# Attention: each batch's weighing of the values one place later, and the normalising of batches 1 and 3 ahead of the low halves around them

### What is the reference?

```python
q = jnp.einsum('bsh,dh->bsd', x, q_w).reshape(b, s, NH, QHD)[..., :NOPE]   # b = 4, s = 256, NH = 16, NOPE = 128
kv = jnp.einsum('bsh,dh->bsd', x, kv_w)
...
scores = jnp.einsum('bqnd,bknd->bnqk', q, k) * scale
scores = jnp.where(causal, scores, -1000000000.0)
p = jax.nn.softmax(scores, axis=-1)
attn = jnp.einsum('bnqk,bknd->bqnd', p, v).reshape(b, s, NH * VD)
attn_out = jnp.einsum('bsd,hd->bsh', attn, o_w)
```

### What was edited?

In the steps with fill units, all three lists change. TensorE: the weighing of batch 0 moves behind batch 3's scores and batch 1's transposes, the weighings of batches 1 and 2 move behind the transposes of batches 2 and 3. ScalarE: the high halves of the weighed values move in the same way. VectorE: their low halves too; batch 1 is normalised at the head of the step, and batch 3 directly behind batch 2. The last head, which has no fill units, keeps its order. No instruction is added or taken away.

```diff
@@ tensor, step
             scores(n + 2, j, 2)
             turn(n, 0)
             fill(1)
-            weigh(n, j, 0)
             scores(n + 3, j, 3)
             turn(n + 1, 1)
+            weigh(n, j, 0)
             fill(2)
+            turn(n + 2, 2)
             weigh(n + 1, j, 1)
-            turn(n + 2, 2)
             fill(3)
+            turn(n + 3, 3)
             weigh(n + 2, j, 2)
-            turn(n + 3, 3)
             fill(4)
@@ scalar, step
             exps(n + 2, 2)
             fill(1)
-            high_o(n, j, 0)
             high_p(n + 1, 1)
             exps(n + 3, 3)
+            high_o(n, j, 0)
             fill(2)
+            high_p(n + 2, 2)
             high_o(n + 1, j, 1)
-            high_p(n + 2, 2)
             pack(j, g * 16 + 32)
             fill(3)
+            high_p(n + 3, 3)
             high_o(n + 2, j, 2)
-            high_p(n + 3, 3)
             fill(4)
@@ vector, step
+            normalize(n + 1, 1)
             maxes(n + 2, 2)
             fill(0)
             low_p(n, 0)
-            normalize(n + 1, 1)
             fill(1)
-            low_o(n, j, 0)
             maxes(n + 3, 3)
             low_p(n + 1, 1)
             normalize(n + 2, 2)
+            normalize(n + 3, 3)
+            low_o(n, j, 0)
             fill(2)
+            low_p(n + 2, 2)
             low_o(n + 1, j, 1)
-            low_p(n + 2, 2)
-            normalize(n + 3, 3)
             fill(3)
+            low_p(n + 3, 3)
             low_o(n + 2, j, 2)
-            low_p(n + 3, 3)
             fill(4)
```

### What did one profiled run look like?

The page is one execution under the profiler, slowest core; times in us unless marked ns, Lnnn a source line. Parts: engine busy times, 40 slices in busy tenths (PEclk is TensorE's granted clock), DMA queues, the critical chain, the costliest instruction groups (busy, mean ns, idle before and its releaser), DMA issues. The chain is left out here.

```text
span 838.7 us, 11966 instructions
## 1 busy us (share of the span) xinstructions
PE 753.9 (90%) x3972; PEld 562.7 (67%) x3972; DVE 612.3 (73%) x1235; ACT 452.2 (54%) x953; POOL 326.1 (39%) x183
## 2 busy tenths in 40 slices
PE   6985788788869999999999999997788999999996
PEld 2432233334424689898898889987566889898985
DVE  3688999999998777857874776686475373737376
ACT  3696655666646266736763774576543252525151
POOL 9007999898868731111120211112252030303030
PEclk9996999999999999999999999999889999999999
DMA  8000000000000301000010010000125452525201
GB/s 295 20 1 1 0 1 0 0 1 0 0 1 0 102 1 51 26 27 26 27 41 11 25 50 26 20 20 20 57 75 132 142 161 60 157 62 160 59 0 50
DMA packets 14458, 39.98 MB, mean 48 GB/s; under 512 B 2368, under 2 KB 3904, under 8 KB 14288
## 3 DMA queue, kind: packets, MB, share of 16 engines
q1 hardware_dynamic: 14416, 39.46, 15.5%
HBM read 38.34 MB, written 1.11 MB: 47 GB/s over the span
## 5 line engine op out<-in xcount | busy, mean ns | idle before, releaser
L307 POOL TENSOR_TENSOR m_ring<-m_du,m_b_sb 128x1024 f32<-128x1024 f32 x64 | 149.6, 2358 | 66.7 <-DVE m_du L703 46.2
L730 DVE TENSOR_TENSOR_SCAN m_ring<-ps,m_ring 128x1024 f32<-128x1024 f32 x64 | 145.3, 2281 | 4.5 <-POOL m_ring L307 2.8
L998 POOL TENSOR_TENSOR a_wl<-raw,a_wh 128x1024 fp32r<-128x1024 f32 x16 | 39.9, 2496 | 246.2 <-ACT a_wh L1184 246.2
L420 PE MATMUL ps<-m_ring,ident 128*128 128x512 f32 x256 | 128.7, 618 | 0.0
L1505 POOL TENSOR_TENSOR e_wl<-raw,e_wh 128x512 fp32r<-128x512 f32 (+1 forms) x55 | 57.3, 1047 | 161.0 <-ACT e_wh L1610 85.8
L599 ACT ACTIVATE ps<-m_delta,m_negA 128x510 f32<-128x510 f32 x128 | 82.6, 682 | 6.3 <-DVE m_ring L730 4.2
L854 PE MATMUL ps<-e_rms_hi,e_wh 128*128 128x512 f32 x200 | 79.7, 398 | 4.7 <-ACT e_sg L1623 3.2
L420 PEld LDWEIGHTS ps<-m_ring,ident 128*128 128x128 f32 x256 | 50.8, 199 | 43.7 <-issue 41.0
L855 PE MATMUL ps<-e_rms_lo,e_wh 128*128 128x512 f32 x200 | 79.6, 398 | 0.0
L856 PE MATMUL ps<-e_rms_hi,e_wl 128*128 128x512 f32 x200 | 79.3, 396 | 0.0
L550 ACT ACTIVATE m_b_sb<-ps 128x512 f32<-128x512 f32 x64 | 38.0, 594 | 64.2 <-PE ps L364 64.1
(11 more groups left out here) (198 smaller groups left out, 2052.6 us busy)
## 6 DMA issues: line engine op xcount, KB each, us to landing
raw<-in_expert_w SPq DMA_DIRECT2D x30, 384.0 KB, 3.5
raw<-in_attn_w SPq DMA_DIRECT2D x20, 512.0 KB, 3.3
e_wb<-wt SPq DMA_DIRECT2D x20, 256.0 KB, 4.5
e_wb<-wt SPq DMA_DIRECT2D x4, 448.0 KB, 5.7
e_wb<-wt SPq DMA_DIRECT2D x4, 384.0 KB, 4.6
e_wb<-wt SPq DMA_DIRECT2D x4, 320.0 KB, 4.6
m_first<-in_xT SPq DMA_DIRECT2D x2, 512.0 KB, 5.5
x<-in_x_tok SPq DMA_DIRECT2D x1, 1024.0 KB, 10.3
```

The source lines that it names most:

```text
L307: nc.gpsimd.tensor_tensor(split(slot(n)), du[:, pair_of(ph):pair_of(ph) + 2, halves(ph)], b_sb[:, n % B_BUFS:n % B_BUFS + 1, :].to_broadca ...
L420: nc.tensor.matmul(ps[:, Y_BANK + c, :], ident[:, :], slot(n)[:, c * HALF:(c + 1) * HALF], start=False, stop=False, skip_group_check=True) ...
L730: nc.vector.tensor_tensor_scan(slot(n), dA_of(n), slot(n), 0.0, ALU.mult, ALU.add).then_inc(scan_done, 1)
L998: nc.gpsimd.tensor_tensor(w[1][:, j, :], raw[:, j, :], w[0][:, j, :].bitcast(F32), ALU.subtract).then_inc(w_done, 1)
```

### What were the times without the change?

| | |
|---|---|
| time, median of 3 (lowest, highest) | 842.04 us (841.83, 843.49) |
| the profiled execution's own time, and its span | 840.52 us, 838.7 us |
| granted TensorE clock, mean | 0.974 |
| TensorE matmuls busy over the span | 753.9 us (90%) |
| VectorE, ScalarE, GpSimd busy | 612.3 (73%), 452.2 (54%), 326.1 us (39%) |
| attention's probabilities normalised from, to | 304.8 us, 581.2 us |
| matmuls busy from 460 to 480 us, granted clock | 19.92 of 20 us, 1.00 |

### What was expected?

TensorE was taken to bound the attention stage; 11 x 0.3 - 4 x 0.25 = +2.3 us, set at +1.9 for a little saved at the last head's start, gave 843.9 us, range 838.5 to 847.0.

### What happened to the run time?

The edit hardly moved the run time (-0.31%).

The changed kernel took 839.82 us (median of 7, 838.35 to 841.12) against 842.48 us (median of 7, 841.83 to 844.57): ratio 0.9969, 95% interval 0.9957 to 0.9982. It is faster by 0.3%; slower by 0.2% had been forecast, with the measured time inside the stated range.

What follows compares the result with a forecast made beforehand.

Steps and rivals of the forecast that it cites:

- What bounds the stage, and what is removed: Attention stage: TensorE bounds it; later weighing removes batch 0's wait for low-half probabilities, at most 11 x 0.3 + 4 x 0.45 = 5 us.
- Where the new wait stands: On TensorE at batch 2's transposes, reached at 475.7 us but needing batch 2's normalising, worked out for 476.3 us.
- The heads at the start of a group: Four heads behind an output projection: VectorE's idle time absorbs the delay, new stall near 0.2 us against 0.45, 0.25 saved each.
- The size of the new wait: At batch 2's transposes TensorE stalls 0.6 us where it stalled 0.3, adding 0.3 us in each of 11 heads.
- the push: VectorE normalising batch 1 ahead of batch 2's maxima delays the chain over exponentials and unit 1's high half by 0.37 us.
- the short waits ahead of batch 1's and batch 2's weighings: TensorE's waits before these weighings cost nothing, because a wait of 0.21 us leaves the matmuls at their usual pace.
- The way to the other side: Batch 2's probabilities are normalised in time, the whole wait goes: 842.0 - 4.5 = 837.5 us; faster by over 0.2% given 0.27.

### Why was the prediction wrong?

The forecast was 843.9 us, slower by 0.2%; the kernel took 839.8 us against 842.5, faster by 0.3%.

**The main cause.** In attention TensorE is the limit, and a head's length is its work plus its waits. The change took away a wait of 0.27 us a head ahead of batch 0's weighing and set one of 0.23 us ahead of batch 2's transposes, which shows as 0.20 us more in the projection where it stands; all the other works together came out 0.05 us shorter. A head went from 15.68 to 15.56 us, the stage from 267.83 to 266.09 us. It needs both parts. With the weighings moved alone the stage took 270.65 us, since transposes moved ahead then wait for their normalising; with batch 3's normalising moved as well, 266.00 us; with batch 1's too, as in the change, 266.09. No run had the late weighings with batch 1's normalising early and batch 3's late. So the gain is that of the late weighings together with the early normalising of batch 3. The early normalising of batch 1 brings next to nothing in this order: it spares batch 1's transposes a wait of 0.24 us and puts one of like size ahead of batch 2's. Both normalisings without the late weighings cost 7.2 us in the stage and 0.9% in the time.

A wait also lengthens the work behind it. With that counted, the waits removed had cost 0.45 us a head: 0.37 ahead of batch 0's weighing (the projection 1.76 us for 1.49, the weighing 0.74 for 0.64) and 0.04 each ahead of batch 1's and batch 2's. The new wait costs 0.29 us (the projection 1.69 us for 1.45, the transposes 0.30 for 0.25). So the waits are 0.15 us less, and the new succession of works takes back 0.03.

**What bounds the stage, and what is removed: right.** The forecast read the weight loads' waits for the probabilities' low half as the cost, and counted only batch 0's, at 0.3 us a head. They went, and unit 1's projection, which held that wait, fell by 0.27 us.

**Where the new wait stands: right.** It was forecast at batch 2's transposes, for batch 2's normalising, and the trace of the changed kernel names just that: a weight load idle 0.52 us until the normalising is done.

**The heads at the start of a group: near.** The forecast had four heads behind an output projection, each 0.25 us shorter, 1.0 us in all. Three stand behind one, the first has none ahead of it; from scores to scores the four became 0.17, 0.13, 0.30 and 0.15 us shorter, 0.75 us in all.

**The size of the new wait: wrong, and this is the step that failed.** The forecast let TensorE stall 0.6 us there where it had stalled 0.3; it stalls 0.23. So its sum had +0.3 us in each of the other 11 heads, 3.3 us more, and the trace has 1.0 us less, -0.09 us each. It held that batch 1's normalising, having only 0.33 us of idle time to hide in, pushes everything behind it by 0.37 us: the maxima, the exponentials, unit 1's high half, its low half, and so batch 2's normalising. But a delay goes through an instruction only where that one waits for the delayed chain. Here that was the copy of unit 1's high half (unit 1 is the second of the six projections for the next head). In the kernel before, ScalarE began it at 472.80 us, as TensorE's last matmul of that projection ended (472.36 + 0.40 = 472.76). In the changed kernel it began 0.09 us after the start of the exponentials' last instruction (472.96 against 472.87), so the exponentials would have let it begin at 472.57 + 0.09 = 472.66 before: it had 0.14 us of slack towards them. Against the same head's start, the maxima came 0.26 us later in the changed kernel, the end of the exponentials 0.24 us, the high half 0.10 us and the low half 0.08 us (473.57 - 473.43, less the 0.06 us by which this head began later), not 0.37. The rows of the kernel before:

```profile
472.36 0.40 PE L856 MATMUL ps<-a_rowsh,a_wl 128*128 128x512 f32 x1
...
472.57 0.19 ACT L1196 ACTIVATION_READ_ACCUMULATOR a_p<-a_p,a_nmax 128x1 f32 x1
472.80 0.60 ACT L1188 ACTIVATE a_qh<-ps 128x512 fp32r<-128x512 f32 x1
```

Batch 2's normalising ended at 475.90 us by the old trace's time, where 476.3 had been worked out. Of that 0.4 us, 0.3 is the push, which was 0.08 us and not 0.37. Of the push 0.14 us went in the slack at the high half, and 0.11 had gone at the maxima already: VectorE began batch 1's normalising 0.08 us before the low half ahead of it ended (470.73 against 470.12 + 0.69 = 470.81 us), and it took 0.67 us and not 0.70. The other 0.1 us lies behind unit 1's low half, where instructions overlap in the same way: the maxima began 0.62 us after the start of a low half of 0.69 us. A run shows the push directly: with batch 1's normalising alone put back to its old place, batch 2's ended 0.08 us earlier in the head. That kernel took 839.94 us and a head 15.53 us, only 0.03 us less, where the forecast's own working gives 0.3 us less; but there batch 1's transposes wait instead, so the 0.03 us is a balance.

**What was left out.** The forecast had every work at the same price in any succession. It isn't, as the last section shows: three weighings behind transposes take 0.24 us more in a head, the projections, scores and transposes in their new places 0.21 us less. That nearly cancels, so it did not turn the sign. It also put the short waits ahead of batch 1's and batch 2's weighings at nothing; removing them gave 0.08 us a head. And it never asked what batch 3's early normalising is for: with batch 1 normalised in its old place, a head took 0.34 us more without it.

**The way to the other side.** The forecast named a full removal of the wait, 837.5 us, though its stated range ended at 838.5. That is not what happened here, but it can be had: with batch 1's weighing put back ahead of batch 2's transposes the new wait is gone, a head takes 15.27 us and the kernel 834.72 us, 0.9% less than the kernel before. Of these 7.5 us the stage accounts for 6.1; the rest lies outside it, where nothing was changed, and no run shows its cause.

### What carries over to other kernels?

When a cost is moved into a chain on another engine, follow it instruction by instruction and ask at each what let it start in the old trace: where that was another engine's work, the delay shrinks by the slack there, and summing the whole push overstates it. In a software pipeline on an engine that is full, a consumer put later is paid for by what moves up into its place; look at the readiness of that one, and move its producer in the same edit (here the normalising of batch 3, 4.7 us). In this kernel it paid to keep other work on TensorE, here batch 1's weighing, ahead of the transposes that would wait (4.4 us in the stage). Compare stages by the length of the stage in the trace when the clock differs elsewhere.

### What did the runs show of the hardware?

A work's time on TensorE, from its first matmul to the first of the next work, depended on what stood ahead of it, without any wait in the rows. Means over the 11 heads; a weighing behind a projection without a wait is batch 1's, with its weighing put back ahead of batch 2's transposes:

| work | behind | us |
|---|---|---|
| a projection of queries or keys | transposes | 1.48 |
| the same | a weighing | 1.45 |
| scores of a batch | a projection | 0.69 |
| the same | a weighing | 0.74 |
| a weighing | a projection or scores, no wait | 0.64 |
| a weighing | transposes | 0.72 |

How long a weight load sat idle does not tell what that cost. Where the profile has 0.21 us idle ahead of batch 1's weighing, as before the change, that weighing took 0.68 us; the same weighing with no wait took 0.64 us, so the wait cost 0.04 us. An idle time of 0.52 us cost, in a usual head, 0.34 us ahead of batch 0's weighing and 0.30 us ahead of batch 2's transposes, the work behind the wait counted in. But 0.25 us ahead of batch 1's transposes, with the weighings moved alone, cost 0.26 us: 0.20 in batch 3's scores (0.89 us for 0.69) and 0.06 in the transposes. The first three idle times stand behind a projection, the last behind scores. In the rows a load is that far ahead of its own matmul: 0.23 us at the end of a projection (load 475.59, matmul 475.82 us) and 0.11 us at the end of scores (474.09, 474.20 us). That this lead is what hides an idle time is an inference; no run tests it by itself.

The weight load runs under the matmul ahead of it: before the change the load of 475.99 us began while this one was on its way.

```profile
475.82 0.40 PE L856 MATMUL ps<-a_rowsh,a_wl 128*128 128x512 f32 x1
```

The Trainium skill, "TensorE: Matmul & The Clock Gate", section "Architectural detail: the array is 16× 32×32, not 1× 128×128", says that TensorE's queue can pull a weight load ahead of matmuls in flight; the trace agrees, as a load that starts 0.17 us into a matmul of 0.40 us shows.
